# A quad of gathers begins after the third landing of the quad before it

## The chip, the cores and the metric

The kernel runs on one core of a Trainium2 chip. The metric is the time of one execution on the device, in microseconds (us). The median of three runs of the kernel before the change is 5107.52 us (5106.97 to 5111.89).

The core has five engines that run side by side, each with its own list of instructions: TensorE (PE, matmuls), VectorE (DVE), ScalarE (ACT), GpSimd (POOL) and SyncE (SP). They wait for each other by semaphores. A DMA adds 16 to its semaphore in all when its data has landed.

## The reference

The reference is a graph network of two layers over 6250 nodes and 200,000 edges. An edge has a source `src`, a destination `dst` (the edges are sorted by it) and attributes. The second layer is the one that the change touches. Cut to what matters, it is:

```python
f0, f1 = x0 @ Wl1_0, einsum(x1, Wl1_1)         # one row of 160 numbers per node
h = silu(edge_attr_16 @ Wfc1);  w = h @ Wfc2   # 192 weights per edge
e0, e1 = f0[src], f1[src]                      # the source node's row, per edge
mid = products of w, e0, e1 and edge_attr_4    # the message of an edge
n = segment_mean(mid, dst)                     # over the edges of a destination
out = sc + (n @ Wa) * (n @ Wl2)                # then added to x, and a layer norm
```

The step `f0[src], f1[src]` is a gather: for every edge, a row of 640 bytes is fetched from the table `f` in device memory.

## The kernel before

The first layer runs from the start to about 3036 us, the edge stage of the second layer from there to the end. This stage stands in one block of the code (lines 2155 to 2600). There is one block per engine in it, and the order of each engine's work is written out by hand; the semaphores named below are all that sets the order between engines.

- A **tile** is 128 edges. A **quad** is 4 tiles (512 edges); there are 392 quads. A **pair** (`BATCH`, index `k`) is two quads, `g` = 0 and 1. A round is `AHEAD` = 4 pairs, 8 quads; the loops run over 49 rounds, with `t` the round and `h` the pair within it.
- **GpSimd** (lines 2294 to 2309) does nothing here but gathers. `gather(t, i)` is quad `n = t * RING + i`. It waits until the message of quad n - 8 is made (`s_msg`, the buffer `fg[i]` is free; `RING` = 8) and, for every second quad, until the indices are there (`s_index`). Then it issues four indirect DMAs, one per tile (`v` = 0 to 3, line 2302), each of 128 rows and 80 KB, which all add to the same semaphore `s_fg[i]`.
- **VectorE** (lines 2311 to 2437): `message(t, h, g)` waits until the whole quad has landed (`s_fg[i]` at 64 more per round), then multiplies weights and gathered rows into `prod` (lines 2349 and 2351). `onehots` (lines 2325, 2330, 2332) makes the matrices that sort the messages by destination, once a pair, after the message of its second quad. `add` (line 2364) adds the sums of an earlier quad, `clear`, `finish` and `normalise` finish one tile of nodes per round.
- **ScalarE** (lines 2439 to 2509): `silu` once a pair, and `indices(t, h)` (line 2451), which casts the source numbers of a pair of the next round to integers as soon as the gathers that read the old ones have landed.
- **TensorE** (lines 2511 to 2601): in each step the sums of an earlier quad (line 2539), the weights of a quad (line 2526) and, once a pair, the hidden layer (line 2517).
- **SyncE** loads the edge attributes and stores the results.

`reached` waits on a semaphore unless the value is zero or less; `place_of(v)` is the place of tile v in the buffer.

Of the kernel before, what the change touches and what calls it, by code (L numbers as in the profile page):

```python
# [43 lines left out]
QUAD = 4  # L44
# [524 lines left out]
def gnn_kernel(nc, A, out, scratch):  # L569
# [14 lines left out]
    with outer:  # L584
        def sb_in(ctx, stage=""):
            return lambda n, s, d=fp32: ctx.enter_context(nc.sbuf_tensor(stage + n, s, d))

        def ps_in(ctx, stage=""):
            return lambda n, s, d=fp32: ctx.enter_context(nc.psum_tensor(stage + n, s, d))
# [34 lines left out]
        with nc.cleanup_on_exit(), ExitStack() as ctx:  # L624
            sb, ps = sb_in(ctx), ps_in(ctx)

            def sem(n):
                return nc.alloc_semaphore(name=n)
# [1259 lines left out]
        with ExitStack() as ctx:  # L1888
            sb, ps, sem = sb_in(ctx, "n_"), ps_in(ctx, "n_"), sem_in(ctx, "n_")
# [265 lines left out]
        with ExitStack() as ctx:  # L2155
            sb, ps, sem = sb_in(ctx, "q_"), ps_in(ctx, "q_"), sem_in(ctx, "q_")
            AHEAD, BATCH = 4, 2 * QUAD
# [17 lines left out]
            index = sb("index", [P, AHEAD, BATCH], i32)  # L2175
# [26 lines left out]
            s_a16 = [sem(f"a16_{h}") for h in range(AHEAD)]  # L2202
            s_a4 = [sem(f"a4_{h}") for h in range(AHEAD)]
            s_fg = [sem(f"fg{i}") for i in range(RING)]
            s_index, s_hot, s_hsum, s_oh = sem("index"), sem("hot"), sem("hsum"), sem("oh")
            s_scal_t, s_hid, s_step = (sem(n) for n in ("scal_t", "hid", "step"))
            s_msg, s_add = sem("msg"), sem("add")
# [12 lines left out]
            def reached(engine, semaphore, value):  # L2220
                if not isinstance(value, int) or value > 0:
                    engine.wait_ge(semaphore, value)

            with nc.Block() as block:
# [68 lines left out]
                @block.gpsimd  # L2293
                def _(pool):
                    def gather(t, i):
                        n = t * RING + i
                        reached(pool, s_msg, n - RING + 1)
                        if i % 2 == 0:
                            pool.wait_ge(s_index, t * AHEAD + i // 2 + 1)
                        pool.sem_inc(s_begun, 1)  # L2300
                        for v in range(QUAD):
                            nc.gpsimd.indirect_dma_start(out=fg[:, i, place_of(v), :], out_offset=None, in_=f_tab,  # L2302
                                                         in_offset=bass.IndirectOffsetOnAxis(ap=index[:, i // 2, i % 2 * QUAD + v:i % 2 * QUAD + v + 1], axis=0)).then_inc(s_fg[i], 16)

                    for i in range(RING):
                        gather(0, i)
                    with pool.Fori(1, ROUNDS) as t:
                        for i in range(RING):
                            gather(t, i)

                @block.vector
                def _(dve):
# [29 lines left out]

                    def message(t, h, g):
                        i, k = h * 2 + g, t * AHEAD + h
                        dve.wait_ge(s_fg[i], (t + 1) * (16 * QUAD))
                        w = ps_w[:, g, :, :, :].rearrange("p v b w -> p (v b) w")
                        at = slice(g * QUAD, (g + 1) * QUAD)
                        for part, c in enumerate((0, 64)):
                            nc.vector.tensor_tensor(prod[:, h % 2, at, part, 0:NS], w[:, :, c:c + NS], fg[:, i, :, 0:NS], ALU.mult)  # L2349
                        for part, c in enumerate((128, 160)):  # L2350
                            last = nc.vector.tensor_tensor(prod[:, h % 2, at, part, NS:D0].rearrange("p v (i u) -> p v i u", u=NV),  # L2351
                                                           w[:, :, c:c + NV].unsqueeze(2).broadcast_to([P, QUAD, 3, NV]),
                                                           fg[:, i, :, NS:D0].rearrange("p v (i u) -> p v i u", u=NV), ALU.mult)
                        last.then_inc(s_msg, 1)
# [84 lines left out]
                @block.scalar  # L2439
                def _(act):  # L2440
                    def silu(k, par):
                        act.wait_ge(s_step, 1 if isinstance(k, int) and k == 0 else k * 2)
                        nc.scalar.activation(hidden[:, par, :, :].rearrange("p b (a e) -> p b a e", a=PAIRS),
                                             ps_h[:, :].rearrange("p (a b e) -> p b a e", a=PAIRS, b=PAIRS), ACT.Silu, scale=0.25).then_inc(s_hid, 1)

                    def indices(t, h):
                        k = t * AHEAD + h
                        for i in (2 * h, 2 * h + 1):
                            reached(act, s_fg[i], t * (16 * QUAD))
                        act.sem_inc(s_begun, 1)  # L2450
                        nc.scalar.copy(index[:, h, :], src_q[:, bass.ds(k * 2, 2), :].rearrange("p j v -> p (j v)")).then_inc(s_index, 1)

                    def take(i, added):
                        slot = act.value_load(tile_slot[0:1, bass.ds(i, 1)], min_val=0, max_val=SLOTS_E - 4)
                        act.wait_ge(s_add, added)
                        act.sem_inc(s_begun, 1)
                        nc.scalar.copy(full[:, :, :], sums[:, bass.ds(slot, 4), :]).then_inc(s_full, 1)

                    def features(i, half):
                        for tile, c, at in ((ta, 4, 0), (tb, 2, 256)):  # L2460
                            nc.scalar.copy(tile[:, :, 2 * half:2 * half + 2, :],
                                           ps_f[:, at:at + 64 * c].rearrange("p (q c n) -> p c q n", q=2, c=c)).then_inc(s_fc, 1)

                    def result(i):
                        reached(act, s_y, i)
                        nc.scalar.copy(made[:, :], ps_f[:, 0:OUT]).then_inc(s_fr, 1)

                    def deviation(i):
                        act.wait_ge(s_var, i + 1)
                        nc.scalar.activation(std[:, :], mean_var[:, 1:2], ACT.Sqrt, bias=eps[:, :]).then_inc(s_std, 1)  # L2470

                    def iteration(t, tile=None, before=None, last=False):
                        for h in range(AHEAD):
                            k = t * AHEAD + h
                            if not last or h < AHEAD - 1:
                                silu(k + 1, (h + 1) % 2)
                            elif tile is not None:
                                stepped(act, k * 2)
                            if tile is not None:
                                if h == 0:  # L2480
                                    take(tile, t * (4 * AHEAD) - 4)
                                if h in (1, 2):
                                    features(tile, h - 1)
                                if h == 3:
                                    result(tile)
                            if not last:
                                indices(t + 1, h)
                            if h == 0 and before is not None:
                                deviation(before)

                    for h in range(AHEAD):
                        indices(0, h)
                    act.wait_ge(s_w, WEIGHTS)
                    silu(0, 0)
                    iteration(0)
                    iteration(1)
                    iteration(2, 0)
                    with act.Fori(3, ROUNDS - 1) as t:
                        iteration(t, t - DONE_LAG, t - DONE_LAG - 1)
                    iteration(ROUNDS - 1, ROUNDS - 3, ROUNDS - 4, last=True)  # L2500
                    deviation(ROUNDS - 3)
                    for i in (ROUNDS - 2, ROUNDS - 1):
                        take(i, 4 * BATCHES)
                        for half in range(2):
                            stepped(act, 2 * BATCHES + LATE + (i - ROUNDS + 2) * 3 + half)
                            features(i, half)
                        stepped(act, 2 * BATCHES + LATE + (i - ROUNDS + 2) * 3 + 2)
                        result(i)
                        deviation(i)
# [94 lines left out]
        with ExitStack() as ctx:  # L2604
            sb, ps, sem = sb_in(ctx, "e_"), ps_in(ctx, "e_"), sem_in(ctx, "e_")
            AHEAD = 4
# [24 lines left out]
            s_fg = [sem(f"fg{i}") for i in range(AHEAD)]  # L2631
# [312 lines left out]
        with ExitStack() as ctx:  # L2944
            sb, ps, sem = sb_in(ctx, "f_"), ps_in(ctx, "f_"), sem_in(ctx, "f_")
# [10 lines left out]
            AHEAD = 4  # L2956
# [296 lines left out]
```

## Time and profile before

| | |
|---|---|
| median of three runs | 5107.52 us (5106.97 to 5111.89) |
| the profiled execution | 5106.04 us |
| its span, first to last instruction | 5104.4 us |
| edge stage of the second layer, first to last gather issued | 3038.3 to 5049.2 us |
| gathers in it (line 2302) | 1568, busy 1534.5 us |
| busy over the whole span | PE 75%, DVE 79%, POOL 61%, ACT 23% |
| mean granted TensorE clock | 0.874 |

The profile is of one execution. Times in a timeline are counted from its first instruction. "Idle before" is the time in which the engine had no work just before an instruction, and the arrow names what ended it; "issue" stands where nothing that the profile shows was waited for. A gather's own duration is GpSimd's work on it; the data lands later. In the chain of work that ended last, a piece "DMA q_fg" runs from a gather's start to its landing.

### The profile page before, as it was taken

To read this page: it belongs to the slowest core of one execution; us is meant where nothing else is said; L and a number is where in the kernel's file an instruction comes from. 1 tells how busy PE (TensorE), PEld (TensorE's weight loads), DVE (VectorE), ACT (ScalarE), POOL (GpSimd) and SP (SyncE) were. 2 spreads that over 40 slices of the span, in tenths; PEclk is the share of its full clock that TensorE was granted. 3 is DMA by queue.
4 is the path that set the end of the run, shared out by engine and by line. 5 is a ranking of instruction groups with operands and counts; after the bars stand their busy time and mean duration, and the time that the engine had idled before them with its cause. 6 is when DMAs were issued, how large, how long until landed. Compare 5 with 4: busy or idle time off the path is not lost. (4 is left out here: it accounts for less than half of the span.)

```text
span 5104.4 us, 111434 instructions
## 1 busy us (share of the span) xinstructions
PE 3816.2 (75%) x32521; PEld 3004.3 (59%) x32521; DVE 4049.4 (79%) x7309; ACT 1166.0 (23%) x3217; POOL 3097.8 (61%) x3249
## 2 busy tenths in 40 slices
PE   4677777777777778858999777777766777677765
PEld 3355555555555556648989465555555555555554
DVE  8799999999999999847777457777777777777775
ACT  1233333333333333320000221111111211111111
POOL 0477777777777777770000137777777777777774
PEclk8788888999888899879999798888888888888887
DMA  3444444444444444428888233333333333333332
GB/s 113 126 118 115 114 115 115 115 115 114 111 114 111 113 115 124 127 90 270 274 271 264 57 98 73 76 77 76 76 76 76 76 76 76 78 76 76 76 76 46
DMA packets 602395, 572.30 MB, mean 112 GB/s; under 512 B 183060, under 2 KB 491412, under 8 KB 602308
## 3 DMA queue, kind: packets, MB, share of 16 engines
q0 software_dynamic: 150528, 258.71, 19.0%
q1 hardware_dynamic: 414772, 227.28, 17.6%
q10 hardware_dynamic: 37008, 85.28, 5.3%
q8 instruction: 38, 0.62, 0.1%
q14 instruction: 49, 0.40, 0.0%
HBM read 412.44 MB, written 158.52 MB: 112 GB/s over the span
## 5 line engine op out<-in xcount | busy, mean ns | idle before, releaser
L1026 POOL DMA_INDIRECT messages<-stage,place x1568 | 1508.0, 962 | 615.0 <-issue 443.4
L2302 POOL DMA_INDIRECT q_fg<-f,q_index x1568 | 1534.5, 979 | 492.2 <-issue 463.3
L1328 PEld LDWEIGHTS ps_m<-by_attr,turned 128*128 128x128 f32 x6272 | 1019.5, 212 | 220.8 <-issue 137.8
L1328 PE MATMUL ps_m<-by_attr,turned 128*128 128x160 f32 x6272 | 1121.6, 336 | 10.9 <-DVE by_attr L1118 6.5
L2539 PE MATMUL q_ps_m<-q_prod,q_onehot_sh 128*32 128x160 f32 x12544 | 587.7, 335 | 538.2 <-DVE q_sums L2364 538.2
L2539 PEld LDWEIGHTS q_ps_m<-q_prod,q_onehot_sh 128*32 128x32 f32 x12544 | 402.8, 121 | 657.9 <-DVE q_sums L2364 552.9
L1237 ACT COPY stage<-ps_m 128x320 f32<-128x320 f32 x784 | 345.2, 441 | 1315.5 <-PE ps_m L1328 1315.5
L2364 DVE SCALAR_TENSOR_TENSOR q_sums<-q_ps_m,split_q,q_sums 128x161 f32 x784 | 301.5, 385 | 422.8 <-issue 347.1
L1118 DVE STREAM_TRANSPOSE by_attr<-by_node 128x2048 f32<-128x2048 f32 (+1 forms) x294 | 547.9, 1915 | 2.7 <-ACT by_node L1212 2.7
L1490 PE MATMUL ps_g<-rows_in,local 128*128 128x161 f32 x3328 | 466.0, 301 | 87.8 <-DVE local L1450 87.8
L1490 PEld LDWEIGHTS ps_g<-rows_in,local 128*128 128x128 f32 x3328 | 459.7, 190 | 94.5 <-DVE local L1450 94.5
L1109 DVE SCALAR_TENSOR_TENSOR masked<-ps_at,quarter,nat 128x2048 f32<-128x2048 f32 x196 | 460.8, 2351 | 7.0
L2526 PE MATMUL q_ps_w<-q_wfc,q_hidden 64*128 64x192 f32 x3136 | 428.9, 400 | 42.1 <-DVE q_prod L2351 39.8
L1112 DVE STREAM_TRANSPOSE turned<-masked 128x2048 f32<-128x2048 f32 x196 | 453.1, 2312 | 6.8
L1298 PE MATMUL ps_y<-w_xy,xt 32*128 32x256 f32 (+3 forms) x1176 | 368.3, 557 | 64.2 <-ACT by_node L1212 45.6
L2351 DVE TENSOR_TENSOR q_prod<-q_ps_w,q_fg 128x384 f32<-128x384 f32 x784 | 396.7, 548 | 0.0
L1212 ACT ACTIVATE by_node<-ps_y 128x256 f32<-128x256 f32 (+1 forms) x980 | 388.3, 484 | 17.7 <-PE ps_y L1298 17.7
L2526 PEld LDWEIGHTS q_ps_w<-q_wfc,q_hidden 64*128 64x128 f32 x3136 | 293.1, 217 | 112.0 <-DVE q_prod L2351 56.0
L1980 POOL MEMSET n_wn_a<- 128x320 f32 x1 | 0.4, 364 | 556.3 <-POOLq L1565 556.3
L1450 DVE TENSOR_TENSOR local<-iota,rows_in 128x512 f32<-128x512 f32 x416 | 280.6, 685 | 55.3 <-POOL acc L1441 44.3
L2349 DVE TENSOR_TENSOR q_prod<-q_ps_w,q_fg 128x256 f32<-128x256 f32 x784 | 292.7, 415 | 31.5 <-DMA q_fg<-f,q_index 25.9
L2517 PE MATMUL q_ps_h<-q_scal_t,q_wfc 128*128 128x128 f32 x1568 | 268.2, 323 | 24.0 <-DVE q_counted L2423 24.0
(245 smaller groups left out, 4043.3 us busy)
## 6 DMA issues: line engine op xcount, KB each, us to landing
nat<-in_edge_attr SPq DMA_DIRECT2D x392, 256.0 KB
rows_in<-messages ACTq DMA_DIRECT2D x208, 324.0 KB, 3.5
rows_in<-messages SPq DMA_DIRECT2D x208, 324.0 KB, 3.4
messages<-stage,place POOLq DMA_INDIRECT x1568
q_fg<-f,q_index POOLq DMA_INDIRECT x1568
messages<-zeros ACTq DMA_DIRECT2D x49, 324.0 KB, 2.2
q_a<-in_edge_attr SPq DMA_DIRECT2D x196, 64.0 KB
xw<-in_x SPq DMA_DIRECT2D x98, 80.0 KB
```

Of the source, the lines that this page charges most:

```text
L1026: nc.gpsimd.indirect_dma_start(out=msgs, out_offset=bass.IndirectOffsetOnAxis(ap=place[:, r, k:k + 1], axis=0), in_=stage[:, r, k, :], in_ ...
L1109: nc.vector.scalar_tensor_tensor(masked[:, :, :], at, quarter[:, half:half + 1], nat[:, :, :].rearrange("p t (j w) -> p (t j) w", w=32), A ...
L1112: nc.vector.transpose(turned[:, r, half, :], masked[:, :, :].rearrange("p t w -> p (t w)")).then_inc(s_turn, 1)
L1118: nc.vector.transpose(by_attr[:, r, :, c, :].rearrange("p k c h -> p c k h"), by_node[:, r, c, :]).then_inc(s_attr, 1)
L1212: nc.scalar.activation(by_node[:, r, c, b], bank[:, at:at + size].rearrange("p (b c) -> p c b", b=8), ACT.Copy, scale=factor).then_inc(s_e ...
L1298: return nc.tensor.matmul(bank[:, at:at + cols.stop - cols.start], source[rows, :], weights[rows, cols], start=True, stop=True, tile_posit ...
L1328: last = nc.tensor.matmul(ps_m[g % BANKS][:, k % 2 * D0:k % 2 * D0 + D0], turned[:, r, half, k * P:(k + 1) * P], by_attr[:, r, k, :, half] ...
L1490: last = nc.tensor.matmul(ps_g[u % BANKSZ][:, 0:W1_], local[:, u % RINGZ, j, :], rows_in[:, u % RINGZ, j, 0:W1_], start=(j == 0), stop=(j ...
L2302: nc.gpsimd.indirect_dma_start(out=fg[:, i, place_of(v), :], out_offset=None, in_=f_tab, in_offset=bass.IndirectOffsetOnAxis(ap=index[:, i ...
L2351: last = nc.vector.tensor_tensor(prod[:, h % 2, at, part, NS:D0].rearrange("p v (i u) -> p v i u", u=NV), w[:, :, c:c + NV].unsqueeze(2).b ...
L2526: last = nc.tensor.matmul(ps_w[:, g, half, b, 0:192], hidden[rows, par, 2 * g + b, :], wfc2[rows, :], start=True, stop=True, tile_position ...
L2539: nc.tensor.matmul(ps_m[strip, g, 0:D0], oh_sh[:, strip], prod[:, h % 2, g * QUAD + place_of(v), 1 if c < 3 else 0, :], start=(v == 0), st ...
```

## The change

The third gather of each quad (`v == QUAD - 2`) adds its 16 to a semaphore of its own, `s_third`; the other three keep `s_fg[i]`, which now gains 48 per round. Ahead of quad n GpSimd waits for `s_third` at 16n. The message on VectorE and the index cast on ScalarE wait for both semaphores. Nothing else is altered: the same gathers into the same buffers, with the same products.

```diff
--- before.py
+++ after.py
@@ -2202,6 +2202,7 @@
             s_a16 = [sem(f"a16_{h}") for h in range(AHEAD)]
             s_a4 = [sem(f"a4_{h}") for h in range(AHEAD)]
             s_fg = [sem(f"fg{i}") for i in range(RING)]
+            s_third = sem("third")
             s_index, s_hot, s_hsum, s_oh = sem("index"), sem("hot"), sem("hsum"), sem("oh")
             s_scal_t, s_hid, s_step = (sem(n) for n in ("scal_t", "hid", "step"))
             s_msg, s_add = sem("msg"), sem("add")
@@ -2297,10 +2298,11 @@
                         reached(pool, s_msg, n - RING + 1)
                         if i % 2 == 0:
                             pool.wait_ge(s_index, t * AHEAD + i // 2 + 1)
+                        reached(pool, s_third, n * 16)
                         pool.sem_inc(s_begun, 1)
                         for v in range(QUAD):
                             nc.gpsimd.indirect_dma_start(out=fg[:, i, place_of(v), :], out_offset=None, in_=f_tab,
-                                                         in_offset=bass.IndirectOffsetOnAxis(ap=index[:, i // 2, i % 2 * QUAD + v:i % 2 * QUAD + v + 1], axis=0)).then_inc(s_fg[i], 16)
+                                                         in_offset=bass.IndirectOffsetOnAxis(ap=index[:, i // 2, i % 2 * QUAD + v:i % 2 * QUAD + v + 1], axis=0)).then_inc(s_third if v == QUAD - 2 else s_fg[i], 16)
 
                     for i in range(RING):
                         gather(0, i)
@@ -2342,7 +2344,8 @@
 
                     def message(t, h, g):
                         i, k = h * 2 + g, t * AHEAD + h
-                        dve.wait_ge(s_fg[i], (t + 1) * (16 * QUAD))
+                        dve.wait_ge(s_fg[i], (t + 1) * (16 * (QUAD - 1)))
+                        dve.wait_ge(s_third, (k * 2 + g + 1) * 16)
                         w = ps_w[:, g, :, :, :].rearrange("p v b w -> p (v b) w")
                         at = slice(g * QUAD, (g + 1) * QUAD)
                         for part, c in enumerate((0, 64)):
@@ -2446,7 +2449,8 @@
                     def indices(t, h):
                         k = t * AHEAD + h
                         for i in (2 * h, 2 * h + 1):
-                            reached(act, s_fg[i], t * (16 * QUAD))
+                            reached(act, s_fg[i], t * (16 * (QUAD - 1)))
+                        reached(act, s_third, (k - AHEAD + 1) * 32)
                         act.sem_inc(s_begun, 1)
                         nc.scalar.copy(index[:, h, :], src_q[:, bass.ds(k * 2, 2), :].rearrange("p j v -> p (j v)")).then_inc(s_index, 1)
```

## Rows read from the trace of the kernel before

**Rows 1.** The tile view of q_fg, second layer's gathers and who waited (us, times).

```profile
L2302 POOL DMA_INDIRECT q_fg<-f,q_index x1568: 942/946/1829, 3038.3 to 5049.2; - x196
...
  POOL q_fg L2302: 14.0, 46
```

**Rows 2.** The page, busy time by engine and the group of line 2302.

```profile
PE 3816.2 (75%) x32521; PEld 3004.3 (59%) x32521; DVE 4049.4 (79%) x7309; ACT 1166.0 (23%) x3217; POOL 3097.8 (61%) x3249
...
L2302 POOL DMA_INDIRECT q_fg<-f,q_index x1568 | 1534.5, 979 | 492.2 <-issue 463.3
```

**Rows 3.** Timeline of GpSimd: start us, duration us; in brackets idle before.

```profile
4061.91 1.05 POOL L2302 DMA_INDIRECT q_fg<-f,q_index  x1 [0.30 <-issue]
4063.27 0.95 POOL L2302 DMA_INDIRECT q_fg<-f,q_index  x1 [0.30 <-issue]
4064.52 0.95 POOL L2302 DMA_INDIRECT q_fg<-f,q_index  x1 [0.30 <-issue]
4065.78 0.94 POOL L2302 DMA_INDIRECT q_fg<-f,q_index  x1 [0.30 <-issue]
```

**Rows 4.** Timeline near the start of the stage, GpSimd and VectorE.

```profile
3085.47 1.21 DVE L2332 TENSOR_TENSOR q_onehot_sh<-q_onehot,q_a 128x1024 f32<-128x1024 bf16 x1
...
3085.69 1.81 POOL L2302 DMA_INDIRECT q_fg<-f,q_index  x1 [0.30 <-issue]
```

**Rows 5.** Timeline of VectorE in the steady stage.

```profile
4058.40 0.74 DVE L2349 TENSOR_TENSOR q_prod<-q_ps_w,q_fg 128x256 f32<-128x256 f32 x2
...
4059.99 0.41 DVE L2325 TENSOR_TENSOR q_onehot<-iota,dst_q 128x256 bf16<-128x256 f32 x1
...
4060.93 1.22 DVE L2332 TENSOR_TENSOR q_onehot_sh<-q_onehot,q_a 128x1024 f32<-128x1024 bf16 x1
...
4065.17 0.38 DVE L2364 SCALAR_TENSOR_TENSOR q_sums<-q_ps_m,split_q,q_sums 128x161 f32 x1 [0.16 <-DVE q_sums L2364]
...
4068.46 0.76 DVE L2349 TENSOR_TENSOR q_prod<-q_ps_w,q_fg 128x256 f32<-128x256 f32 x2 [0.29 <-DMA q_fg<-f,q_index]
```

**Rows 6.** Timeline of VectorE early in the stage, two pairs of quads.

```profile
3092.88 1.22 DVE L2332 TENSOR_TENSOR q_onehot_sh<-q_onehot,q_a 128x1024 f32<-128x1024 bf16 x1
...
3100.06 1.22 DVE L2332 TENSOR_TENSOR q_onehot_sh<-q_onehot,q_a 128x1024 f32<-128x1024 bf16 x1
```

**Rows 7.** Windows view, four pairs: us, busy PE PEld DVE ACT POOL, clock, DMA.

```profile
4041.00:4082.00 41.00, 28.80 (x387) 22.84 (x386) 30.83 (x75) 7.82 (x17) 31.17 (x32) 0.88 0.33 76
```

**Rows 8.** Chain over the stage: start us, us, what; stretches from issue to landing.

```profile
4065.78 2.66 DMA q_fg<-f,q_index
...
4680.23 2.70 DMA q_fg<-f,q_index
...
4885.00 2.50 DMA q_fg<-f,q_index
...
5049.22 5.01 DMA q_fg<-f,q_index
```

**Rows 9.** Timeline in the first layer, ScalarE's copies and GpSimd's scatters.

```profile
1021.35 0.43 ACT L1237 COPY stage<-ps_m 128x320 f32<-128x320 f32 x1 [6.76 <-PE ps_m L1328]
...
1022.59 1.01 POOL L1026 DMA_INDIRECT messages<-stage,place  x1 [2.34 <-ACT stage L1237]
...
1026.90 0.43 ACT L1237 COPY stage<-ps_m 128x320 f32<-128x320 f32 x1 [3.00 <-PE ps_m L1328]
...
1028.14 0.96 POOL L1026 DMA_INDIRECT messages<-stage,place  x1 [0.75 <-ACT stage L1237]
```

**Rows 10.** Timeline at the start of the stage, index casts and first gather.

```profile
3037.16 0.49 ACT L2451 CAST q_index<-src_q 128x8 int32<-128x8 f32 x4 [2.64 <-PEq L1932]
...
3038.30 1.01 POOL L2302 DMA_INDIRECT q_fg<-f,q_index  x1 [14.84 <-ACT q_index L2451]
```

**Rows 11.** Timeline of TensorE in one pair of quads.

```profile
4055.93 1.29 PE L2539 MATMUL q_ps_m<-q_prod,q_onehot_sh 128*32 128x160 f32 x32 [3.37 <-DVE q_sums L2364]
...
4062.35 0.44 PE L2562 MATMUL q_ps_f<-q_wl,q_tb 128*128 128x162 f32 x2
```

## The prediction

> **What bounds the kernel now.** The change touches only the second layer's edge stage, which the tile view of q_fg places from the first gather at 3038.3 us to the last at 5049.2 us [rows 1]. The page gives GpSimd 61% of the span and VectorE 79% [rows 2]; read alone, that points at VectorE, but both are means over stages. So I read the stage itself, in this order: GpSimd's timeline, VectorE's, the start of the stage, and the chain.
>
> GpSimd's timeline shows one gather every 1.25 us, 0.95 us of work and a gap of 0.30 us, with no longer pause in the stretches read [rows 3]. The count agrees: 1568 gathers from 3038.3 to 5049.2 are 2010.9 us, or 1.283 each, 5.13 a quad; 1567 steps of 1.25 alone are 1959. The other 52 us are longer gathers: busy 1534.5 us against 1568 x 0.946 = 1483 at the median, 51 more [rows 1, 2]. They come from VectorE. The gather at 3085.69 took 1.81 and ended 0.82 after the one-hot product of line 2332, which ran from 3085.47 to 3086.68 [rows 4]. One of 1.05 at 4061.91 began 0.24 before a product's end [rows 3, 5]. These fit one form: a gather that starts while the product runs is held until the product's end, and is longer by (product's end - its start - 0.13); one that is already under way is not held.
>
> VectorE is not the bound. Early in the stage, while gathered quads lay ready, it made a pair of quads in 7.2 us (product of line 2332 at 3092.88, next at 3100.06) [rows 6]; later a pair takes the gathers' 10.3, and over four pairs it is busy 30.8 of 41.0 us, a pair in 7.7 [rows 7]. It waits for gathers: the second quad's message of a pair starts at the landing. The chain has the gather issued at 4065.78 landing 2.66 later, at 4068.44, and the multiply of line 2349 begins at 4068.46 [rows 5, 8]. So the rate of the stage is GpSimd's gather rate, and anything added between two gathers adds to the time.
>
> **The change part by part.**
>
> *The wait ahead of each quad.* Quad n may only be begun once the third gather of quad n-1 has landed. Before, nothing kept GpSimd's sequencer from reaching the gathers ahead of time, apart from the ring and the indices; it waited for VectorE in only 46 of 1568 cases, 14.0 us [rows 1]. Now the loop between two quads is:
> - first to third gather of a quad: 2 x 1.25 = 2.50 us [rows 3];
> - third gather's start to its landing. The chain has 24 such stretches; without the last one (5.01, the final quad, which fetches the padding node again and again and for which no gather waits) they are 2.50 to 2.70, the middle 2.61 [rows 8]. I take 2.62;
> - from the landing to the start of the next gather. No row shows GpSimd waiting for a landing here. The nearest is the first layer, where it is out of work and waits for ScalarE: copy 1021.35 + 0.43 = 1021.78, scatter at 1022.59, so 0.81; copy 1026.90 + 0.43 = 1027.33, scatter at 1028.14, again 0.81 [rows 9]. The lower bound is VectorE's 0.02 after a landing [rows 5, 8], the upper 0.95 at the start of the stage (four index casts from 3037.16, about 0.19 for the first, gather at 3038.30) [rows 10]. I take 0.81: same engine, same kind of instruction, same loss of everything queued ahead.
>
> Quad period: 2.50 + 2.62 + 0.81 = 5.93 us. The fourth gather starts 1.25 after the third and is done after 2.20, so it and its gap fit in the 3.43 us that the loop spends on the third's landing and the restart.
>
> *What the holds by VectorE become.* The fourth gather lands at 1.25 + 2.62 = 3.87 after the third's start, the next quad's first gather starts at 3.43: so the landing is 0.44 after that start. The message of a pair's second quad begins there; line 2325 runs from 1.59 to 2.00 after it and line 2332 from 2.53 to 3.75 (4058.40; 4059.99; 4060.93) [rows 5], that is at 2.03 to 2.44 and 2.97 to 4.19 of the new quad. Its gathers start at 0, 1.25, 2.50 and 3.75. Only the fourth starts inside such a stretch and is held, by 4.19 - 3.75 - 0.13 = 0.31, and the fourth is not in the loop. So I count no hold: the 52 us go away, which the period above already says.
>
> *What waits behind the new wait.* GpSimd's queue holds nothing but gathers. VectorE reads the later quads later; its own need, 7.7 us of work a pair with the node tiles' share [rows 7], stays under 2 x 5.93 = 11.86. TensorE's idle before line 2539 only grows (3.37 us before the matmuls at 4055.93); from there to the end of that step at 4062.79 are 6.9 us [rows 11]; with VectorE's sums behind it (the last until 4065.55 [rows 5]) that round trip is 9.6, also under 11.86. ScalarE's index casts run four pairs ahead.
>
> *The third gather's own semaphore.* VectorE's message and ScalarE's index cast each wait for one semaphore more. On VectorE this stands ahead of an instruction that waits for a landing anyway, on ScalarE it is four pairs early. Nothing on the path: a step more on VectorE's side has the room between 7.7 and 11.86 a pair.
>
> *Freely inside a quad.* The four gathers already follow each other with no wait between them [rows 3]. Nothing.
>
> **The sum.** 391 steps of 5.93 and 3.75 to the last gather are 2322.4 us, against 2010.9: +311.5. The tail after the last gather stays. The profiled execution took 5106.0 (span 5104.4), 1.5 under the median of the runs, 5107.5. So 5417.5 for such an execution, 5419 for the median: about 6% slower.
>
> By the Trainium skill (DMA: Bandwidth & Descriptors, Anatomy of one DMA, SWDGE path) a transfer issued by GpSimd costs 2.0 us plus its bytes over 436 GB/s, and the sequencer's dispatch some 50 ns of that; 80 KB would give an estimated 2.19 us. The trace does not agree: 2.50 at the least for the landing, 0.81 for the restart [rows 8, 9].
>
> **The rivals.**
>
> *The restart is hidden (no measurable change).* If the next gather could stand decoded at the engine and start at the landing as VectorE's multiply does, the period is 2.50 + 2.62 + 0.02 = 5.14, the stage 2013, the time about 5110. Against it: both restarts in [rows 9] show 0.81, with an instruction that depends on the semaphore in the same way. A part of it, say only the usual gap of 0.30, gives 5.42, +112, about 5220.
>
> *The wait is free and the holds vanish (faster).* Place: the head of each quad. If landing and restart together take no more than 2.50 us, the third has always landed when GpSimd comes by, the period is 5.00, and if the quads also lose their phase against line 2332 the 52 us are gone: 391 x 5.00 + 3.75 = 1959, about 5056. The point from which it decides is 2.63 (5.13 - 2.50) for landing plus restart; the least of [rows 8] and the restart of [rows 9] give 3.31. The figures of the Trainium skill named above would give this outcome.
>
> *The holds fall into the loop (slower still).* The third gather starts 0.06 after the end of line 2325 and 0.47 ahead of line 2332. If VectorE's message starts half a microsecond earlier in the new quad than I have it (a restart of 1.28), or a pair is late by two microseconds so that a first gather is caught, line 2332 holds a gather of the loop, once a pair by up to 0.86 (1.81 - 0.95 [rows 3, 4]): 196 x 0.86 = +169 at most, 5588.
>
> *The change doesn't do what it says.* At quad n the threshold is 16n, and thirds 0 to n-1 give just 16n. It can't be met earlier or by another gather. I see no case here.
>
> **How the numbers follow.** The forecast, its terms within their bounds: 0.82. Slower still by holds: 0.08. A restart hidden in part (about 5220): 0.04. Hidden wholly: 0.03. Free and faster: 0.03. The terms of the forecast: 2.50 for landing with 0.70 for restart, a tenth under [rows 9], give 5.70, +222; 2.70 with 0.95 give 6.15, +397. The ends are unlikely together, as the mean landing is well known; I take 5365 to 5505. What a measurement of this kernel can tell from no change is about 0.2%, 10 us. Faster by more: 0.03; within: 0.03; slower by more: 0.94.
>
> **What would show it.** GpSimd's timeline: three starts 1.25 apart, the fourth too (or 0.3 longer work), then a gap of about 1.24 (5.93 - 3.75 - 0.94) that names the landing of q_fg. Idle time before line 2302 near 492 + 391 x 0.94 = 860 us. The tile view: last gather at about 5361. VectorE's waits for q_fg of hundreds of us. The forecast is wrong if the gap is 0.3 (restart hidden) or if gathers of 1.3 to 1.8 us stand at first, second or third place of the quads.

## The result, and the profile after

The changed kernel takes 5453.71 us in the median of 8 runs (5447.08 to 5459.81), the kernel before 5108.19 (5106.49 to 5111.89): a ratio of 1.0676, with 1.0664 to 1.0688 as its 95% interval. The change costs 345.5 us. The profiled execution took 5448.3, with a span of 5446.3.

The page of the kernel after, busy time and the groups of the gathers, of the message's first half and of the index casts:

```profile
PE 3879.3 (71%) x32521; PEld 3042.3 (56%) x32521; DVE 4065.7 (75%) x7309; ACT 1160.6 (21%) x3217; POOL 3137.9 (58%) x3249
...
L2304 POOL DMA_INDIRECT q_fg<-f,q_index x1568 | 1575.4, 1005 | 794.9 <-issue 418.6
...
L2352 DVE TENSOR_TENSOR q_prod<-q_ps_w,q_fg 128x256 f32<-128x256 f32 x784 | 294.9, 418 | 403.9 <-DMA q_fg<-f,q_index 398.2
...
L2455 ACT CAST q_index<-src_q 128x8 int32 (+1 forms) x196 | 38.4, 197 | 1389.5 <-DMA q_fg<-f,q_index 1386.9
```

The first two lines answer to [rows 2]. VectorE's work hardly grows, 4049.4 to 4065.7. GpSimd's idle time before its gathers grows from 492.2 to 794.9, and the gathers themselves are 41 us longer. Engines wait longer for the table rows: VectorE's message for 398.2 us where it was 25.9 in the kernel before, ScalarE's index casts for 1386.9 where they were 389.6.

The tile view of q_fg in the kernel after (duration min/median/max, first and last start; then how long others waited for it, and how often), which answers to [rows 1]:

```profile
L2304 POOL DMA_INDIRECT q_fg<-f,q_index x1568: 940/946/1973, 3036.0 to 5390.5; - x196
...
  ACT q_index L2455: 1386.9, 189
  DVE q_prod L2352: 398.2, 231
  POOL q_fg L2304: 361.5, 418
```

From first to last gather are 2354.5 us in place of 2010.9: +343.6, all of the change. Of GpSimd's 418 stretches in this view, 282 (320.0 us) name a gather's landing. The other 136 (41.4 us) name VectorE's message and are 0.30 long each: the plain gap between two gathers, and no wait. At the heads of the other quads the gap stands under "issue". A quad takes 6.01 in the mean.

GpSimd's timeline of the kernel after (start, duration, idle before it and what ended it), in the steady stage: first a quad that isn't ordinary, then two that are, and the place where the odd gap comes back:

```profile
4001.39 0.94 POOL L2304 DMA_INDIRECT q_fg<-f,q_index  x1 [1.18 <-DMA q_fg<-f,q_index]
4004.03 0.94 POOL L2304 DMA_INDIRECT q_fg<-f,q_index  x1 [1.70 <-issue]
4005.27 1.31 POOL L2304 DMA_INDIRECT q_fg<-f,q_index  x1 [0.30 <-issue]
4006.89 0.94 POOL L2304 DMA_INDIRECT q_fg<-f,q_index  x1 [0.30 <-issue]
4009.13 0.94 POOL L2304 DMA_INDIRECT q_fg<-f,q_index  x1 [1.30 <-DMA q_fg<-f,q_index]
4010.38 0.95 POOL L2304 DMA_INDIRECT q_fg<-f,q_index  x1 [0.30 <-issue]
4011.63 0.95 POOL L2304 DMA_INDIRECT q_fg<-f,q_index  x1 [0.30 <-issue]
4012.88 0.94 POOL L2304 DMA_INDIRECT q_fg<-f,q_index  x1 [0.30 <-issue]
4015.00 0.94 POOL L2304 DMA_INDIRECT q_fg<-f,q_index  x1 [1.17 <-DMA q_fg<-f,q_index]
...
4018.74 1.39 POOL L2304 DMA_INDIRECT q_fg<-f,q_index  x1 [0.30 <-issue]
4020.85 0.94 POOL L2304 DMA_INDIRECT q_fg<-f,q_index  x1 [0.72 <-issue]
...
4135.92 0.94 POOL L2304 DMA_INDIRECT q_fg<-f,q_index  x1 [1.70 <-issue]
```

The quad at 4009.13 is the predicted picture: four starts 1.25 apart, 1.17 idle, the next quad 5.87 later. The quad at 4015.00 has its fourth gather held by VectorE (1.39 us of work) and still takes 5.85: the hold only fills what would have been idle. The quad at 4001.39 shows what I had not foreseen: its second gather starts 2.64 after its first, not 1.25, with no releaser, and the next quad is 7.74 behind the first. The same gap comes back at 4135.92, 131.9 us or 22 quads later.

VectorE's timeline of the kernel after, for the held gather at 4018.74:

```profile
4015.55 0.76 DVE L2352 TENSOR_TENSOR q_prod<-q_ps_w,q_fg 128x256 f32<-128x256 f32 x2 [1.56 <-DMA q_fg<-f,q_index]
...
4017.15 0.41 DVE L2327 TENSOR_TENSOR q_onehot<-iota,dst_q 128x256 bf16<-128x256 f32 x1
...
4018.10 1.21 DVE L2334 TENSOR_TENSOR q_onehot_sh<-q_onehot,q_a 128x1024 f32<-128x1024 bf16 x1
```

The product of line 2334 (2332 before) ends at 4019.31, which is 0.57 after the gather's start; less 0.13 that is 0.44, and the gather is 1.39 − 0.946 = 0.44 longer. VectorE idles 1.56 before the message of the new landing.

### The profile page after: what moved, and what is told of

Its sections match the earlier page's. It is cut to its first block and busy times, and to the rows that moved or that the text cites. A ratio compares the mean times of both kernels' runs of the same rounds, so it can differ in the third digit from the quotient of the medians.

```text
span 5446.3 us, 112579 instructions
## 1 busy us (share of the span) xinstructions
PE 3879.3 (71%) x32521; PEld 3042.3 (56%) x32521; DVE 4065.7 (75%) x7309; ACT 1160.6 (21%) x3217; POOL 3137.9 (58%) x3249
## 5 line engine op out<-in xcount | busy, mean ns | idle before, releaser
L2304 POOL DMA_INDIRECT q_fg<-f,q_index x1568 | 1575.4, 1005 | 794.9 <-issue 418.6
L2543 PE MATMUL q_ps_m<-q_prod,q_onehot_sh 128*32 128x160 f32 x12544 | 629.6, 352 | 631.5 <-DVE q_sums L2367 631.5
L2543 PEld LDWEIGHTS q_ps_m<-q_prod,q_onehot_sh 128*32 128x32 f32 x12544 | 421.0, 127 | 770.5 <-DVE q_sums L2367 643.4
L2530 PE MATMUL q_ps_w<-q_wfc,q_hidden 64*128 64x192 f32 x3136 | 441.9, 409 | 220.9 <-DVE q_prod L2354 218.8
L2352 DVE TENSOR_TENSOR q_prod<-q_ps_w,q_fg 128x256 f32<-128x256 f32 x784 | 294.9, 418 | 403.9 <-DMA q_fg<-f,q_index 398.2
L2530 PEld LDWEIGHTS q_ps_w<-q_wfc,q_hidden 64*128 64x128 f32 x3136 | 305.8, 225 | 299.3 <-DVE q_prod L2354 235.4
L2455 ACT CAST q_index<-src_q 128x8 int32 (+1 forms) x196 | 38.4, 197 | 1389.5 <-DMA q_fg<-f,q_index 1386.9
```

The costliest lines, as they stand in the source:

```text
L2530: last = nc.tensor.matmul(ps_w[:, g, half, b, 0:192], hidden[rows, par, 2 * g + b, :], wfc2[rows, :], start=True, stop=True, tile_position ...
L2543: nc.tensor.matmul(ps_m[strip, g, 0:D0], oh_sh[:, strip], prod[:, h % 2, g * QUAD + place_of(v), 1 if c < 3 else 0, :], start=(v == 0), st ...
```

## The experiments

All line numbers are those of the run's own kernel. "Stage" is the time from first to last gather; it is 2010.9 before and 2354.5 after. "Held" is what the gathers of a run take beyond 0.945 each, summed over the trace's records: 53 us before, 94 after. Ratios are to the kernel before, measured beside each run.

**1. The wait, and where it stands.** Four runs vary whether GpSimd waits for a landing, for which one, and where the wait stands.

own_third: the third gather keeps a semaphore of its own, but GpSimd doesn't wait on it.

```diff
--- after
-            s_third = sem("third")
+            s_third = [sem(f"third{i}") for i in range(RING)]
-                        reached(pool, s_third, n * 16)
...
-                        dve.wait_ge(s_third, (k * 2 + g + 1) * 16)
+                        dve.wait_ge(s_third[i], (t + 1) * 16)
-                        reached(act, s_third, (k - AHEAD + 1) * 32)
+                        for i in (2 * h, 2 * h + 1):
+                            reached(act, s_third[i], t * 16)
```

> The third gather has a semaphore of its own in each of the eight buffers, and VectorE's message and ScalarE's index cast wait for it as in the changed kernel, but GpSimd waits for no landing. My theory (the whole cost is the loop over the third landing and the restart): 5108 us, as before the change, within 10. Rival (a part of the cost is the second semaphore on the readers' side): up to 5454, the time of the changed kernel; a tenth of it would show as 5143.

Measured: 5110.44 against 5107.01, ratio 1.0007 (0.9997 to 1.0016); stage 2014.5. The second semaphore, its increments and the readers' extra waits cost nothing that can be measured. All of the loss is GpSimd's wait.

wait_second: the wait asks for the second gather's landing in place of the third's.

```diff
--- after
-... .then_inc(s_third if v == QUAD - 2 else s_fg[i], 16)
+... .then_inc(s_third if v == QUAD - 3 else s_fg[i], 16)
```

> As the changed kernel, but it is the landing of a quad's second gather that the next quad waits for. My theory: a quad lasts the longer of 5.00 us (four gathers) and start of the gather waited for + landing 2.62 + restart 0.80; here 1.25 + 3.42 = 4.67, so the wait is covered by the fourth gather: 5108, plus what pauses of the sequencer cost once its lead is gone (17 of some 1.3 us at most, so up to 5130). Rival (any wait for a landing at the quad's head costs the same, since it takes away the lead of GpSimd's sequencer): 5454.

Measured: 5150.40, ratio 1.0087 (1.0070 to 1.0103); stage 2051.9, +41.0. GpSimd's timeline, across the head of a quad (4032.20), and after the first gather of a later one:

```profile
4030.95 0.95 POOL L2304 DMA_INDIRECT q_fg<-f,q_index  x1 [0.30 <-issue]
4032.20 1.96 POOL L2304 DMA_INDIRECT q_fg<-f,q_index  x1 [0.30 <-issue]
4034.46 0.95 POOL L2304 DMA_INDIRECT q_fg<-f,q_index  x1 [0.30 <-issue]
...
4227.97 0.94 POOL L2304 DMA_INDIRECT q_fg<-f,q_index  x1 [1.53 <-issue]
```

The gaps ahead of quads are the plain 0.30: the wait costs nothing at the head, since landing and restart (3.40) fit in the three gathers (3.75) that then lie between. What is left is other: the holds are 74 us (+21), and there are 17 gaps such as the one at 4227.97, on quads 28, 50, 72 and so on in steps of 22, with 18.6 us above the usual 0.30 (16 of them 1.0 to 1.3 us each, one 0.5). Smaller gaps make up the 1.5 us that are left. The expectation allowed for the gaps, up to 5130, but not for more held time, and is missed by 20. Why the holds grow here isn't shown.

wait_fourth: the wait asks for the fourth's landing.

```diff
--- after
-... .then_inc(s_third if v == QUAD - 2 else s_fg[i], 16)
+... .then_inc(s_third if v == QUAD - 1 else s_fg[i], 16)
```

> As the changed kernel, but the next quad waits for the landing of the fourth gather. My theory: 3.75 + 2.62 + 0.80 = 7.17 us a quad, one gather's step of 1.25 more than the changed kernel: 5454 + 391 x 1.25 = 5943, within 30. Rival (a wait costs the same wherever it stands): 5454.

Measured: 6012.98, ratio 1.1774 (1.1755 to 1.1794), 70 us over the expectation. GpSimd's timeline:

```profile
4001.11 0.94 POOL L2304 DMA_INDIRECT q_fg<-f,q_index  x1 [2.43 <-DMA q_fg<-f,q_index]
...
4008.20 0.94 POOL L2304 DMA_INDIRECT q_fg<-f,q_index  x1 [2.40 <-DMA q_fg<-f,q_index]
4009.44 0.95 POOL L2304 DMA_INDIRECT q_fg<-f,q_index  x1 [0.30 <-issue]
4010.69 1.32 POOL L2304 DMA_INDIRECT q_fg<-f,q_index  x1 [0.30 <-issue]
4012.31 0.95 POOL L2304 DMA_INDIRECT q_fg<-f,q_index  x1 [0.30 <-issue]
4015.71 0.94 POOL L2304 DMA_INDIRECT q_fg<-f,q_index  x1 [2.45 <-DMA q_fg<-f,q_index]
```

and at the head of a quad that isn't ordinary:

```profile
3566.34 0.95 POOL L2304 DMA_INDIRECT q_fg<-f,q_index  x1 [0.30 <-issue]
3571.76 0.94 POOL L2304 DMA_INDIRECT q_fg<-f,q_index  x1 [4.48 <-issue]
```

The quad at 4001.11 takes 7.09, against the expected 7.17: the formula holds for a wait one gather later. The quad at 4008.20 takes 7.51: its third gather is held by 0.37. The third is in the loop in both kernels; what is new is where VectorE's product falls. Its message of the landed quad begins 0.78 ahead of this quad (4007.42), where in the kernel after it begins 0.55 behind the start of the quad at 4015.00, so that the product catches the third gather and not the fourth. The stage is 560.5 us longer than the kernel after's, where 391 × 1.25 are 489. The trace names the other 72: holds ahead of the gather waited for are 77 us in place of 3 (+74), odd gaps 37 in place of 24 (+13), and the stretches from the start of the gather waited for to its landing sum to 15 less, 12 of which are the kernel after's holds of the third itself. The odd gaps stand elsewhere here: one after the first gather of quad 28, and then 17 at the heads of quads 50, 71, 92 and so on to 386, every 21 quads. At 3571.76 the gap is 4.48 in place of 2.42, and the gather starts 2.87 after the landing in place of 0.80.

wait_inside: the wait for the third gather of the quad before stands behind the first gather of a quad, not ahead of it.

```diff
--- after
-                        reached(pool, s_third, n * 16)
                         pool.sem_inc(s_begun, 1)
                         for v in range(QUAD):
+                            if v == 1:
+                                reached(pool, s_third, n * 16)
+                                pool.sem_inc(s_begun, 1)
```

> The wait for the third landing of the quad before stands ahead of the second gather of a quad in place of the first: the same landing, the same number of waits, one gather more in hand. My theory: the loop is third start to the second gather after next, 3.75 us of gathers against 2.62 + 0.80 = 3.42, covered: 5108, up to 5135 with the sequencer's pauses. Rival (the lost lead costs 0.9 a quad wherever the wait stands): 5454.

Measured: 5164.29, ratio 1.0111 (1.0095 to 1.0128); stage 2065.4, +54.4. The same wait, on the same landing, one gather later in the queue: the 289 us that separate this run from the kernel after are what it costs to have one gather in hand behind the one waited for and not two. I had allowed up to 5135 here. The rest is named by the same two items: holds of 73.5 (+21), and 19 odd gaps with 33.5 us, 17 of them on the same quads 28 to 380. GpSimd's timeline of this run:

```profile
4001.87 0.95 POOL L2306 DMA_INDIRECT q_fg<-f,q_index  x1 [0.30 <-issue]
4005.02 0.95 POOL L2306 DMA_INDIRECT q_fg<-f,q_index  x1 [2.21 <-issue]
```

**2. The odd gap every 22 quads.** more_incs puts six more semaphore increments ahead of each quad's wait on GpSimd: if the gap came with a number of instructions of its sequencer, it would come more often.

```diff
--- after
+                        for _ in range(6):
+                            pool.sem_inc(s_begun, 1)
                         reached(pool, s_third, n * 16)
                         pool.sem_inc(s_begun, 1)
```

> The changed kernel with six more semaphore increments of GpSimd's sequencer ahead of each quad's wait. Two questions. Is the sequencer free while it waits for the landing? Then 5454 within 6; if its steps stand in the loop, six of some 0.08 us a quad give + 190. And the pause of 1.39 us after the first gather of every 22nd quad: if it comes after a number of instructions, it moves nearer (each quad has 6 more), at 12 quads or so; if it depends on the gathers, it stays at 22.

Measured: 5455.71, ratio 1.0678 (1.0660 to 1.0695), like the kernel after. The gaps stay on every 22nd quad (28 to 380), so their distance isn't a number of GpSimd's instructions. Six increments more ahead of each wait cost nothing: in the trace they stand 0.08 us apart and are done long before the landing, those at 3654.92 to 3655.31 ahead of a gather at 3659.51. What sets the distance stays open.

**3. The holds by VectorE.** They are 53 us of the kernel before, and the prediction had them leave the loop. First, a VectorE that was meant to hold nothing: one_input makes the comparison of line 2325 and the product of line 2332 with one tile and a constant each (the true one-hot and the harmonics are left out of the computation).

```diff
--- before
-nc.vector.tensor_tensor(oh, numbers..., dst_q..., ALU.is_equal).then_inc(s_hot, 1)
+nc.vector.tensor_scalar(oh, numbers..., 5.0, None, ALU.is_equal).then_inc(s_hot, 1)
-nc.vector.tensor_tensor(onehot_sh[:, h, ...], oh..., a4[:, h, ...]..., ALU.mult).then_inc(s_oh, 1)
+nc.vector.tensor_scalar(onehot_sh[:, h, ...], oh..., 2.0, None, ALU.mult).then_inc(s_oh, 1)
```

> The kernel before, with the two products of VectorE that hold gathers (lines 2325 and 2332) replaced by operations of the same shapes with one input from SBUF and a constant; the one-hot matrices and their products with the harmonics are left out. My theory (gathers are longer than 0.95 us only where such a product with two SBUF inputs is running at their start): no gather is held, the stage is 1567 x 1.25 = 1959 in place of 2011, the time 5107 - 52 = 5055. Rival (the longer gathers have another cause): 5107. Second rival (an operation with one input holds them too while it runs): between the two, with gathers longer by the time left of that operation.

Measured: 5076.40 against 5108.14, ratio 0.9936 (0.9919 to 0.9953); stage 1979.8, −31. Held time falls from 53 to 21 us, and the stage by the same 31. It doesn't fall to nothing, as the theory had it (5055): the new operations, 0.28 and 0.68 us long, hold gathers too, as the second rival says. So the holds are real time in the kernel before, and one-input operations are no cure.

one_input_after is the same edit on the kernel after (with the same part left out).

> The changed kernel with the same two operations replaced and the same part left out. In the changed kernel gathers run over their 0.945 us by some 80 us in all at the fourth place of a quad and by 14 us at the other three. My theory (only first to third are in the loop): 5454 - 14 = 5440. Rival (a held fourth gather delays the next quad too): 5454 - 94 = 5360.

Measured: 5491.43, ratio 1.0751 (1.0733 to 1.0769): 38 us slower than the kernel after, though VectorE does less. Neither the theory nor the rival had this. GpSimd's timeline of this run, and VectorE's:

```profile
4003.63 0.94 POOL L2304 DMA_INDIRECT q_fg<-f,q_index  x1 [1.21 <-DMA q_fg<-f,q_index]
4004.87 0.95 POOL L2304 DMA_INDIRECT q_fg<-f,q_index  x1 [0.30 <-issue]
4006.12 1.28 POOL L2304 DMA_INDIRECT q_fg<-f,q_index  x1 [0.30 <-issue]
4007.71 0.95 POOL L2304 DMA_INDIRECT q_fg<-f,q_index  x1 [0.31 <-issue]
4009.96 0.94 POOL L2304 DMA_INDIRECT q_fg<-f,q_index  x1 [1.30 <-DMA q_fg<-f,q_index]
...
4005.78 0.28 DVE L2327 TENSOR_SCALAR q_onehot<-iota 128x256 bf16<-128x256 f32 x1
4006.10 0.59 DVE L2330 TENSOR_REDUCE q_hot_sum<-q_onehot 128x64 bf16<-128x256 bf16 x1
4006.61 0.68 DVE L2332 TENSOR_SCALAR q_onehot_sh<-q_onehot 128x1024 f32<-128x1024 bf16 x1
```

The shorter operations come earlier in the quad and so reach the third gather, at 4006.12, instead of the fourth. The quad takes 6.33 in place of 5.87. All holds of this run sum to only 52 us against 94 in the kernel after, but 43 of them are on third gathers, against 12. That is 31 of the 42 us by which the stage is longer; for most of the rest the thirds land later by more than their holds, and why isn't shown. This is the third rival of the prediction, holds in the loop, made to happen: what counts is where a hold falls, not how much is held.

The rows show one thing more, which the prediction's form of a hold doesn't have. When the gather at 4006.12 starts, line 2327 is over (4006.06) and line 2332 not yet begun (4006.61): the gather is under way, and is held all the same, to 4007.40, 0.11 after the operation's end at 4007.29. So it is with 145 of the held gathers of this run (45 us) and 64 of one_input (14 us): they began 0.24 to 0.53 us ahead of the operation and ended 0.12 after it. Of the gathers that were under way when a two-input operation of lines 2325 and 2332 began, 290 in the kernel before and 115 in the kernel after, none was held.

split2, split4: the product of line 2332 is computed in two or four parts, 0.68 or 0.42 us each in place of 1.21, so that a gather is held to the end of one part at most.

```diff
--- before
-nc.vector.tensor_tensor(onehot_sh[:, h, :, :, :], ..., ALU.mult).then_inc(s_oh, 1)
+for part in range(parts):                  # parts = 2, or 4
+    at = slice(part * BATCH // parts, (part + 1) * BATCH // parts)
+    last = nc.vector.tensor_tensor(onehot_sh[:, h, at, :, :], ..., ALU.mult)
+last.then_inc(s_oh, 1)
```

> The kernel before, with the product of line 2332 in two parts. In four parts the holds fell to 21 us of work and the stage of gathers by 32 us, but the time by 9 only, since VectorE's three more instructions a pair leave it behind at the end (77 us from the last gather to the end in place of 55). My theory: two parts hold some 30 us, cost VectorE a third of the extra work, and give 5090 (5085 to 5098). Rival (VectorE's lag doesn't depend on the extra instructions): 5100 to 5107.

> The kernel before, with the product of line 2332 cut into four parts of two tiles each. If the port is given back between two parts, a gather is held only to the end of a part: the holds fall from 52 us to 15 or 25 and the time to 5075 or so. Rival (the parts follow so closely that the gather gets no turn between them): holds as before or a little longer, 5107 to 5115.

Measured: split2 5103.04 against 5108.11, ratio 0.9989 (0.9980 to 0.9998), 48 us held; split4 5098.65 against 5108.14, ratio 0.9983 (0.9973 to 0.9992), 21 us held, stage 1979.3. The stage of split4 is 31.6 us shorter, the kernel only 9.5. Both expectations were missed: split4's 5075, because VectorE's lag wasn't counted, and split2's 5090, because the holds hardly fell, which isn't explained. Its time lies in the rival's range, but not for the rival's reason, a lag of VectorE: from the last gather to the end are 55 us as in the kernel before, and 77 in split4. The tile view of split4:

```profile
L2302 POOL DMA_INDIRECT q_fg<-f,q_index x1568: 942/946/1317, 3041.3 to 5020.6; - x196
L2352 DVE TENSOR_TENSOR q_prod<-q_ps_w,q_fg x784: 379/414/426, 3068.7 to 5048.3; 128x256 f32<-128x256 f32 x196
```

The last message begins 27.7 us after the last gather. In the kernel before it begins 5.4 after (5054.6 − 5049.2, by the same view). In split4 VectorE has fallen behind the gathers, and some 22 of the 32 us come back as its tail. Still, of the runs that compute everything split4 is the fastest, by 0.17% over the kernel before, with split2 next, by 0.11%.

split4_after is the four parts on the kernel after.

> The changed kernel, with the product of line 2332 in four parts. There it holds mostly the fourth gather of every second quad, some 80 us in all. My theory (the fourth is not in the loop): its work falls by some 60 us and the time stays, 5454 less at most 10. Rival (a later fourth gather passes its delay on, through its landing and VectorE): 5390 or so.

Measured: 5432.97, ratio 1.0633 (1.0617 to 1.0649), 21 us faster than the kernel after, where at most 10 were expected. The holds of fourth gathers fall from 80 to 8 us, those of third gathers from 12 to 6. If the fourth gathers' holds had been in the loop, some 72 us would have come back, to about 5390; they didn't. The thirds' 6 are part of the 21. The loop itself, third gather's start to the next quad's, is 3.356 in the median in place of 3.395. Why the third lands 0.04 sooner there isn't settled: 391 × 0.04 are the other 15.

## Why the prediction was right, and by what it was off

The forecast was 5419 with a range to 5505; measured are 5453.7, and 5448.3 for the profiled execution against 5417.5. It was right in sign, mechanism and range, and 34 us of 345 too small. That it is no further off is in part luck: its terms were a little too large, by 13 us in all, and it left out 45.

- *The gap between quads.* Predicted: about 1.24 that names the landing, a period of 5.93. Measured in the ordinary quads: 1.17 to 1.30, periods of 5.87 and 5.85, 5.90 in the median. From the third's start to the next quad's first are 3.395 in the median where I had 3.43: the landing, which I took as 2.62, is 2.59 in the median (2.65 in the mean, with the late ones), and from it to the gather's start are 0.80, where I had 0.81 from [rows 9]. The chain has 23 stretches to a landing, not 24; the mean of the 22 that count is 2.59, so 2.62 was a little high. Rows of another stage, another instruction and another releaser gave the price to 0.01, in a situation that was the same: an engine whose next DMA waits for a semaphore with nothing queued ahead of it. By the trace the figures of the Trainium skill that the prediction quotes are too low here for both the landing and the restart.
- *The fourth gather and its gap lie inside.* Right: the quad at 4015.00, with a hold, is no longer than the one at 4009.13, and wait_fourth, which puts it in the loop, pays 1.25 a quad more.
- *The holds.* Predicted: only the fourth gather of every second quad, by 0.31. Measured: the fourth of every second quad, by 0.41 in the mean, 80 us in all, off the loop (split4_after). The form "product's end − gather's start − 0.13" holds to 0.01 us for the two-input products; one_input_after shows that it isn't all there is. And 12 us stand on third gathers and 3 on first and second, where I had none: the third rival in a small part.
- *The idle time before the gathers.* Predicted 860, measured 794.9: the held gathers count as busy, and take up what I had as idle (860 − 80 for the fourth's holds + 24 for the odd gaps would be 804).
- *GpSimd's 46 waits for VectorE.* The 14.0 us of [rows 1] are 0.30 each, the plain gap between two gathers. So no wait of GpSimd for VectorE is seen at all, and nothing in the sum changes by it.
- *The second semaphore costs nothing, nothing is queued behind the wait.* Right: own_third. ScalarE's 1387 us of waiting in the index casts are off the path.
- *The rival of a hidden restart*: false for this kernel. It comes true when one gather more is queued: wait_second has 0.30 at the head, wait_inside 0.30 at the second gather, where its wait stands.
- *The rival of free waits and vanished holds*: false; even wait_second, where the wait at the head is free, has more held time (74 us) than the kernel before (53), not none.

**The step that was mis-sized** is the sum's "391 steps of 5.93", which took every quad to be ordinary: 2322.4 predicted, 2354.5 measured. By its medians the loop is 391 × 5.897 + 3.75 = 2309.5, which is 13 less. Above that lie 24 us of odd gaps after the first gather of 17 quads, 10 in the same quads, whose third gather lands late (6.5 of it because VectorE then holds it, as at 4005.27, 1.31), and 8 in eight of the first 21 quads, where the third landed late too, 2 of it by a hold. The chain of the kernel after (start, duration) shows such landings:

```profile
3083.47 3.92 DMA q_fg<-f,q_index
...
3109.11 3.69 DMA q_fg<-f,q_index
...
3135.75 2.65 DMA q_fg<-f,q_index
```

The remaining 3 are small holds of third gathers. The odd gap isn't to be read from the stage itself in the kernel before: it isn't in its second layer at all. It was in its first layer, though, as a gap of 1.9 to 2.25 that no releaser explains, every 112 scatters (ahead of the scatters at 336.05, 485.92 and 636.18 us), and I had not asked what it was. The timeline of GpSimd in the kernel before:

```profile
482.72 0.96 POOL L1026 DMA_INDIRECT messages<-stage,place  x1 [1.20 <-ACT stage L1237]
485.92 0.95 POOL L1026 DMA_INDIRECT messages<-stage,place  x1 [2.24 <-issue]
487.18 0.96 POOL L1026 DMA_INDIRECT messages<-stage,place  x1 [0.30 <-issue]
```

What stays open is the cause of the odd gap, and why landings in the first 130 us of the stage are late.

## What to carry to other kernels

A wait for a transfer's landing, placed in the queue that issues the transfers, costs landing plus restart, less the steps of the transfer waited for and of those queued behind it. Here that is 3.4 us less 2.5 at the third gather, 3.4 less 1.25 at the fourth, and nothing at the second, where the steps are 3.75. Count the transfers that stay in hand, not the distance in time. And when another engine can hold an instruction up, what counts is whether that instruction is in the loop that sets the rate: less held time in the wrong place made this kernel slower. A lead in a queue also covers costs that no row of its stage shows; look for unexplained gaps of the same engine in stages where it has no lead.

## What the runs showed of the hardware that was not expected

- GpSimd's queue of gathers has a pause of its own: after the first gather of every 22nd quad, 88 gathers, an extra 1.40 us in the kernel after, 1.0 to 1.3 in wait_second (once 0.5) and 1.7 to 2.0 in wait_inside (once 2.65), 17 times in each. In wait_fourth, where no gather is in flight at a quad's head, it comes once after a first gather and then 17 times at the head, 2.07 each, every 21 quads. It isn't seen where the sequencer runs ahead freely (kernel before, own_third), and it doesn't come more often with more instructions (more_incs).
- VectorE's one-input operations on SBUF hold GpSimd's gathers as well: 0.28 and 0.68 us long, they left 21 us of holds in one_input. The Trainium skill (SBUF — State Buffer, SBUF: two separate sides) says that an operation with two SBUF inputs or in a two-port mode takes the port pair that both engines share for its whole length. The gather at 4018.74 agrees, with 0.44 of hold; by the same rule the one-input operations would be in such a mode, which their speed suggests (0.68 us, where the two-input product of the same size takes 1.21) and no run here shows.
- Under a two-input product a gather is longer only if it starts while the product runs, and then by the product's end less its start less 0.13 us; one under way is left alone. Under the one-input operations gathers that had been under way for 0.24 to 0.53 us were held as well, to 0.12 after the operation's end (145 in one_input_after, 64 in one_input).
